# Graph attention: the logit as a plain sum plus a relu-weighted sum, weighted selectors on ScalarE, and four groups of gather buffers

### Which function is being tuned?

```python
for l in range(2):
    xj, xi = x[src], x[dst]                      # 200000 x 128
    attn_in = concatenate([xj, rf, xi], axis=-1)
    h = leaky_relu(attn_in @ A1_w[l] + A1_b[l], negative_slope=0.2)
    e = h @ A2_w[l] + A2_b[l]
    alpha = segment_softmax(e, dst, n)
    gate = sigmoid(edge_conf * G_w[l] + G_b[l])
    msg = (alpha * gate)[:, None] * ((xj @ Wv_w[l] + Wv_b[l]) * rf)
    agg = segment_sum(msg, dst, num_segments=n)
    x = relu(agg + x @ W0_w[l] + W0_b[l])
```

### Which lines change?

- Logit: with A2 folded into the tables, a term was 0.6 z plus a sign times 0.4 |z| (ScalarE's absolute value, VectorE's sign product, ScalarE's sum). Now the tables hold A2 or, where A2 is not negative, 0.2 A2, and the logit is the plain sum of z (ScalarE) plus the sum of relu(z) times 4 or -0.8 (VectorE, one instruction per step). The two engines read opposite halves of `z_ps`, and then change over.
- The edge's gate now scales the relation factors on ScalarE, and the softmax weight goes into the selector: ScalarE forms |dst - column| and then relu(weight - weight * distance). VectorE's comparison and ScalarE's scaling of the messages are gone; the messages' last column is a constant 1.
- `got` has four groups of buffers in place of two, with 16 semaphores.
- One-hots are built for 8 steps at a time: four instructions of 128x1024 in two groups in place of four of 128x512 in each. They stand at another place in VectorE's program. The sums are added in the group whose matmuls made them and not one group later.

The core of the diff:

```diff
+            done(dve.tensor_scalar(fold[:, :], C.a2_row[:, :], 0.0, -0.8, ALU.is_ge, ALU.mult))
+            done(dve.tensor_scalar(C.a2_bend[:, :], fold[:, :], -6.0, -0.8, ALU.mult, ALU.add))
...
+        row_sb = K.sb("row_sb", [P, 2, HALF, 2, P], BF16)
+        got = K.sb("got", [P, GPB, GROUP, 2, D])
+        hot = K.sb("hot", [P, 2, 4, HALF, P], BF16)
...
-                    wait_alone(pool, msg_ready, k * GPB + (g - 1), passed)
+                    wait_alone(pool, msg_ready, k * GPB + (g + 1 - GPB), passed)
...
-                        pe.wait_ge(hot_ready, grp + 1)
-                        waits(pe, msg_ready, grp - 1)
+                        if g % 2 == 0:
+                            pe.wait_ge(hot_ready, k * 2 + (g // 2 + 1))
+                        waits(pe, rel_gated, grp - 1)
+                        waits(pe, bent_summed, grp - 1)
...
+                def distances(at, g):
+                    waits(act, pair_summed, (k - 2) * (BATCH // 2) + (g - 1) % GPB * (GROUP // 2))
                     for j in range(GROUP):
+                        far = act.activation(sel[:, g % 2, j, :], C.iota_free[:, :], ACT.Abs, scale=-1.0,
+                                             bias=dstc[:, at, n:n + 1])
+                    far.then_inc(away_ready, 1)
+                def selectors(g):
+                    act.wait_ge(away_ready, (k - 2) * GPB + (g + 1))
                     for j in range(GROUP):
+                        sels = act.activation(sel[:, g % 2, j, :], sel[:, g % 2, j, :], ACT.Relu,
+                                              scale=wgt[:, par, 1, n:n + 1], bias=wgt[:, par, 0, n:n + 1])
+                    sels.then_inc(sel_ready, 1)
...
                         act.wait_ge(z_ready, k * GPB + (g + 1))
-                        act.activation(bent[:, :, :], z_ps[g % 2][:, :, 0:D], ACT.Abs).then_inc(bare_ready, 1)
                         for j in range(GROUP):
+                            if j == GROUP // 2:
+                                act.wait_ge(high_bent, k * GPB + (g + 1))
+                            total = act.activation(unread[:, 0, g % 2, j, :], z_ps[g % 2][:, j, 0:D], ACT.Copy,
                                                    accum_out=straight_sum[:, par, n:n + 1])
+                            rel = act.activation(gated_rel[:, g % 2, j, :], z_ps[g % 2][:, j, D:2 * D], ACT.Copy,
+                                                 scale=gate[:, par, n:n + 1])
+                            if j == GROUP // 2 - 1:
+                                rel.then_inc(low_read, 1)
+                        rel.then_inc(rel_gated, 1)
...
+                def bend(g, js):
+                    for j in js:
+                        total = dve.scalar_tensor_tensor(out=unread[:, 1, g % 2, j, :], in0=z_ps[g % 2][:, j, 0:D],
+                                                         scalar=0.0, in1=C.a2_bend[:, :], op0=ALU.max,
+                                                         op1=ALU.mult, accum_out=bent_sum[:, par, n:n + 1])
...
+                for g in range(GPB):
...
                     if logits:
+                        dve.wait_ge(z_ready, k * GPB + (g + 1))
+                        waits(dve, bent_summed, k * GPB + (g - 1))
+                        bend(g, (2, 3)).then_inc(high_bent, 1)
+                    if norm and g == 3:
+                        done(9)
+                        dve.tensor_scalar(diag[:, :], C.ident[0:BATCH, 0:BATCH], delta[:, 0:1], None, ALU.mult
...
+                        add_steps(g, (0, 1), place)
+                    if logits:
+                        dve.wait_ge(low_read, k * GPB + (g + 1))
+                        bend(g, (0, 1)).then_inc(bent_summed, 1)
+                        one_hots(k + g // 2, 1 - g // 2, (0, 1) if g % 2 == 0 else (2, 3))
+                    if sums:
+                        add_steps(g, (2, 3), place)
...
                     if logits:
                         weigh(g)
```

More of the change, by code:

```diff
@@ L44 @@
 GPB = BATCH // GROUP
+HALF = BATCH // 2
 SPLITS = 3
@@ L538, in relation_tables @@
         b = K.sb("b", [P, D])
[L539 removed]
+        fold = K.sb("fold", [P, D])
         tab = K.sb("tab", [P, 2, D])
@@ L807, in attention @@
         blk_acc = K.sb("blk_acc", [1, 2, BATCH], I32)
-        gate = K.sb("gate", [P, 2, 2, BATCH])
+        gate = K.sb("gate", [P, 2, BATCH])
+        first = K.sb("first", [P, 2, BATCH])
         mask = K.sb("mask", [BATCH, 2, 3, P])
@@ L811, in attention @@
         dstc = K.sb("dstc", [P, 2, BATCH])
[L812 to L816, removed]
+        row_sb = K.sb("row_sb", [P, 2, HALF, 2, P], BF16)
+        got = K.sb("got", [P, GPB, GROUP, 2, D])
+        hot = K.sb("hot", [P, 2, 4, HALF, P], BF16)
+        unread = K.sb("unread", [P, 2, 2, GROUP, D], BF16)
+        gated_rel = K.sb("gated_rel", [P, 2, GROUP, D])
         straight_sum = K.sb("straight_sum", [P, 2, BATCH])
@@ L844, in attention @@
         rows_in = [K.sem(f"rows_in{i}") for i in range(2)]
-        got_in = [K.gather_sem(C.root, f"got_in{i}") for i in range(2 * GROUP)]
+        got_in = [K.gather_sem(C.root, f"got_in{i}") for i in range(BATCH)]
         cleared = K.sem("cleared")
@@ L849, in attention @@
         z_ready = K.sem("z_ready")
+        low_read = K.sem("low_read")
+        high_bent = K.sem("high_bent")
+        rel_gated = K.sem("rel_gated")
+        bent_summed = K.sem("bent_summed")
+        away_ready = K.sem("away_ready")
         straight_summed = K.sem("straight_summed")
-        bare_ready = K.sem("bare_ready")
-        bent_ready = K.sem("bent_ready")
-        bent_summed = K.sem("bent_summed")
         logit_ready = K.sem("logit_ready")
@@ L887, in emit @@
                     waits(sp, norm_step, k * NS - 2 * NS)
-                    g = C.gate_tab[bass.ds(k - 1, 1), :, :, :].rearrange("b p f j -> (b p) f j")
-                    sp.dma_start(gate[:, q, 0, :], g[:, layer, :]).then_inc(norm_in[q], 16)
-                    sp.dma_start(gate[:, q, 1, :], g[:, 2, :]).then_inc(norm_in[q], 16)
+                    sp.dma_start(first[:, q, :], C.gate_tab[bass.ds(k - 1, 1), :, 2, :]
+                                 .rearrange("b p j -> (b p) j")).then_inc(norm_in[q], 16)
                     sp.dma_start(mask[:, q, :, :].rearrange("s f e -> s (f e)"),
@@ L896, in emit @@
                 if logits:
[L897 to L900, removed]
+                    for h in range(2):
+                        waits(sp, hot_ready, k * 2 + (h - 1))
+                        sp.dma_start(row_sb[:, h, :, :, :].rearrange("p s f e -> p (s f e)"),
+                                     over_partitions(C.row_tab[bass.ds(k * BATCH + h * HALF, HALF), :]
                                                      .rearrange("(a s) w -> a (s w)", a=1))
-                                     ).then_inc(rows_in[g % 2], 16)
-                        if norm and g == 1:
+                                     ).then_inc(rows_in[h], 16)
+                        if norm and h == 0:
                             sums_tables(k, 1 - par)
                 elif par == 0:
-                    sp.wait_ge(hot_ready, NBATCH * GPB - 1)
+                    sp.wait_ge(hot_ready, NBATCH * 2 - 1)
                     sp.dma_start(row_sb[:, 0, :, :, :].rearrange("p s f e -> p (s f e)"),
-                                 over_partitions(C.row_tab[0:GROUP, :].rearrange("(a s) w -> a (s w)", a=1))
+                                 over_partitions(C.row_tab[0:HALF, :].rearrange("(a s) w -> a (s w)", a=1))
                                  ).then_inc(rows_in[0], 16)
@@ L967, in emit @@
                             for s in range(3):
-                                pe.matmul(z_ps[g % 2][:, j, 0:D], hot[:, g % 2, 3, j, :],
+                                pe.matmul(z_ps[g % 2][:, j, 0:D], hot[:, g // 2, 3, g % 2 * GROUP + j, :],
                                           node_q[:, bass.ds(place[j] + s * D, D)],
@@ L971, in emit @@
                         for j in range(GROUP):
-                            pe.wait_ge(got_in[g % 2 * GROUP + j], k0 * (16 * GPB // 2)
-                                       + (par * GPB // 2 + g // 2 + 1) * 16)
-                            last_mm = pe.matmul(z_ps[g % 2][:, j, 0:D], C.ident[:, :], got[:, g % 2, j, 0, :],
+                            pe.wait_ge(got_in[g * GROUP + j], k * 16 + 16)
+                            last_mm = pe.matmul(z_ps[g % 2][:, j, 0:D], C.ident[:, :], got[:, g, j, 0, :],
                                                 start=False, stop=True, skip_group_check=True)
@@ L1037, in emit @@
                     if sums:
-                        scale_group(g)
+                        selectors(g)
                     if sums and g == 0:
@@ L1047, in emit @@
                         act.wait_ge(z_ready, k * GPB + (g + 1))
-                        waits(act, bent_summed, k * GPB + g)
-                        act.activation(bent[:, :, :], z_ps[g % 2][:, :, 0:D], ACT.Abs).then_inc(bare_ready, 1)
```

(167 more changed lines are left out.)

44 lines of the change are left out of this document (12 added, 32 removed).

### Where does the old version spend its time?

How to read it: one execution, slowest core, us unless ns; L and a number is a source line. 1 busy time by engine, 2 the same in 40 slices (tenths; PEclk the granted TensorE clock), 3 DMA queues, 4 the chain that set the end, 5 groups by cost and what they waited for, 6 DMA issues and landing times. The chain is left out here.

```text
span 7930.5 us, 194551 instructions
## 1 busy us (share of the span) xinstructions
PE 6038.0 (76%) x46725; PEld 5005.7 (63%) x46725; DVE 5353.8 (68%) x15840; ACT 3711.5 (47%) x19399; POOL 4926.4 (62%) x5032
## 2 busy tenths in 40 slices
PE   1589999999999958999999999996155555555554
PEld 0278888888888835888888888885133333333332
DVE  3878888888888877888888888887533333333334
ACT  0367777777777744777777777775000000000002
POOL 0066667666666614766666666663277777777771
PEclk9999999999999979999999999997555555555556
DMA  5344454445445434455445444454322222222223
GB/s 122 104 129 140 138 140 138 137 139 140 137 140 140 135 106 139 137 140 141 137 139 139 141 138 138 139 138 122 101 53 53 53 53 53 53 53 53 53 53 107
DMA packets 709911, 894.58 MB, mean 113 GB/s; under 512 B 326064, under 2 KB 455000, under 8 KB 709848
## 3 DMA queue, kind: packets, MB, share of 16 engines
q0 software_dynamic: 214032, 548.99, 25.0%
q1 hardware_dynamic: 495815, 344.88, 16.0%
HBM read 824.24 MB, written 68.91 MB: 113 GB/s over the span
## 5 line engine op out<-in xcount | busy, mean ns | idle before, releaser
L927 POOL DMA_INDIRECT a_got<-source_tab,a_index x3328 | 3323.6, 999 | 1514.0 <-issue 1002.2
L964 PE MATMUL a_z_ps<-rel_tabs,a_hot 128*128 128x256 bf16 x16640 | 2387.2, 275 | 55.6 <-DVE a_hot L1069 39.9
L1331 PE MATMUL s_sum_ps<-s_got,s_sel 128*128 128x129 f32 x3328 | 1148.2, 478 | 1125.4 <-DVE s_sel L1347 910.7
L1313 POOL DMA_INDIRECT s_got<-h_tab,s_index x1664 | 1584.4, 952 | 509.9 <-issue 434.4
L1331 PEld LDWEIGHTS s_sum_ps<-s_got,s_sel 128*128 128x128 f32 x3328 | 800.9, 318 | 1472.6 <-DVE acc L1357 705.3
L964 PEld LDWEIGHTS a_z_ps<-rel_tabs,a_hot 128*128 128x128 bf16 x16640 | 1466.6, 98 | 253.4 <-issue 64.1
L1357 DVE TENSOR_TENSOR acc<-acc,s_sum_ps 128x129 f32 x1664 | 481.9, 290 | 1332.3 <-PE s_sum_ps L1331 1215.6
L1069 DVE TENSOR_SCALAR a_hot<-a_row_sb,iota_part 128x512 bf16<-128x512 bf16 x3336 | 1234.6, 371 | 183.1 <-DMA a_row_sb<-row_tab 182.5
L974 PE MATMUL a_z_ps<-a_got,ident 128*128 128x128 f32 x6656 | 1079.0, 292 | 256.0 <-DMA a_got<-source_tab,a_index 249.0
L1015 ACT ACTIVATE a_msg<-a_msg,a_wgt 128x128 f32<-128x128 f32 x3328 | 1064.4, 403 | 155.6 <-DVE a_wgt L1139 155.6
L1101 DVE SCALAR_TENSOR_TENSOR acc<-acc,a_shrink,a_sum_ps 128x129 f32 x3328 | 1109.9, 334 | 9.3 <-DVE acc L1101 2.4
(11 more groups left out here) (194 smaller groups left out, 5218.7 us busy)
## 6 DMA issues: line engine op xcount, KB each, us to landing
a_row_sb<-row_tab SPq DMA_DIRECT2D x834, 256.0 KB
a_got<-source_tab,a_index POOLq DMA_INDIRECT x3328
s_got<-h_tab,s_index POOLq DMA_INDIRECT x1664, 2.5
source_tab<-n_out SPq DMA_DIRECT2D x196, 128.0 KB, 1.7
own_tab<-n_out SPq DMA_DIRECT2D x196, 64.0 KB, 1.5
m_own<-own_tab SPq DMA_DIRECT2D x28, 448.0 KB, 3.7
a_gate<-gate_tab SPq DMA_DIRECT2D x416, 8.0 KB
skip_tab<-l_other SPq DMA_DIRECT2D x1, 6272.0 KB
```

The source lines that it names most:

```text
L927: pool.indirect_dma_start(got[:, g % 2, j, :, :].rearrange("p f d -> p (f d)"), None, C.source_tab, bass.IndirectOffsetOnAxis(ap=index[:, ...
L964: pe.matmul(z_ps[g % 2][:, j, :], hot[:, g % 2, pack, j, :], C.rel_tabs[:, n, :, :].rearrange("p f d -> p (f d)"), start=(n == 0 and j % 2 ...
L1313: pool.indirect_dma_start(got[:, g, j, 0:D], None, C.h_tab, bass.IndirectOffsetOnAxis(ap=index[:, par, n:n + 1], axis=0)).then_inc(got_in[ ...
L1331: mm = pe.matmul(sum_ps[j // 2][:, j % 2, 0:AW], sel[:, g % 2, j, :], got[:, g, j, :], start=True, stop=True)
```

### What were the times without the change?

| | us |
|---|---|
| median of 3 runs (7898.26 to 7906.32) | 7903.31 |
| span of the profiled execution | 7930.5 |
| TensorE matmul busy | 6038.0 (76%) |
| VectorE busy | 5353.8 (68%) |
| GpSimd busy | 4926.4 (62%) |
| ScalarE busy | 3711.5 (47%) |

### What happened to the run time?

The kernel now needs 10.9% more time.

The changed kernel takes 8764.4 us (median, 8763.5 to 8767.1) against 7902.2 us before (median of four runs, the three of the table ahead among them): 1.1091 times as long, 95% interval 1.1075 to 1.1106, or 862 us more. The span of its profiled execution is 8765.1 us.

A forecast was written before the change was run, and what follows sets the result against it. Two attention groups as one closed loop: 5.15, 3.99 and about 3.1 plus 0.1 us make 12.4, or 6.2 a group against 5.78; times 832, 330 to 430 us slower. Forecast 8,290 us, 8 times in 10 between 8,080 and 8,560.

The forecast's parts named there:

- The new wait: Attention: TensorE cannot start the next group's first matmul until VectorE, after the odd group's logits, builds the second one-hots.
- The loop at full clock: Attention, two groups as one closed loop: 12.4 us, 6.2 a group against 5.78; 330 to 430 us slower over 832 groups.
- The first two terms: TensorE in the loop: even group 5.15 us (4.96 plus estimated 0.2 for small matmuls), odd group until its readers start 3.99.
- the third: VectorE in the loop: four bends at 333 ns, adds 0.67, one-hots 2 x 0.74; about 3.1 us overlapped, plus 0.1.
- GpSimd's pace before: Attention before: GpSimd sets the 5.78 us group, gathers and issue 5.0 us plus 0.58 waiting for buffers; four buffer groups remove it.
- The other side: VectorE reaches the one-hots early enough; TensorE never stands still, group 5.1 us, kernel about 7,350 us; faster had chance 0.14.
- the gather: GpSimd in each attention group: four gathers at 998 ns plus about 0.3 us of issue make 5.0 us.

### Why was the prediction wrong: the wait was found, the clock was not?

- **The main cause.** VectorE, which works in program order, builds the second pair of one-hots only after it has waited for the odd group's logits, and TensorE needs them to begin the next group. TensorE stands still twice in a batch, 2.27 and 1.54 us in the batch looked at, and after most of these pauses its clock is at half for a while. With the one-hots (and the rows they read) ahead of that wait, the changed kernel took 7700.4 us and not 8764.4 us, and the clock from 500 to 2500 us was 0.99 and not 0.91. In the kernel before, one-hots put behind the wait for the logits, and nothing else, took the time from 7928.9 to 8606.3 us.
- **The new wait: right.** The prediction said that the one-hots behind the logits would close a loop over two groups, and that this would outweigh the deeper gather buffers. The trace shows that wait as TensorE's largest, 274.5 us of 2000.
- **The loop at full clock: right in total, in part by luck.** The prediction added up two groups as TensorE's even group, its odd group until the readers start, and VectorE's bends, adds and one-hots: 5.15 + 3.99 + 3.2 us, 12.4 us or 6.2 us a group, and 8,290 us. With matmuls that only fill the wait, the clock stayed at 1.00, a group took 6.22 us and the kernel 8282.6 us. In the changed kernel one such loop ran at full clock from 1009.57 to 1021.95: 4.91 + 4.01 + 3.46 us, 12.38 us. The first two terms are right. In the third, two one-hots took 0.88 us and not 2 x 0.74, and what made up for it had no term: VectorE waited 0.51 us for sums, and TensorE started 0.25 us after the one-hots ended.
- **The step that failed.** The prediction took TensorE's 4.96 and 3.99 us from the kernel before, where TensorE hardly pauses (busy 1892 of 2000 us), and put them into a loop in which it pauses, as if the clock stayed. It names no clock at all, so it put this cost at nothing without a reason. The price is 511 us of the 862 us (8764.4 against 8282.6 us, each by its ratio to the kernel before, 1.1091 and 1.0444). That alone took the time out of the range of 8,080 to 8,560 us: without it the kernel would be near 8,253 us. The page of before held a hint: in its last quarter, where TensorE is busy five tenths, its granted clock is five tenths too.

```profile
PE   1589999999999958999999999996155555555554
...
PEclk9999999999999979999999999997555555555556
```

- **GpSimd's pace before: not shown.** GpSimd was said to set the group of 5.78 us by waiting for its two groups of buffers. The rows of before bear this out in part: from 500 to 2500 us GpSimd waited 200.9 us for the product, and TensorE 95.8 us for gathers. But no run gave the kernel before four groups. In the changed program with one-hots and rows ahead, four groups of buffers took 7700.4 us and two 8756.9 us; this says that the changed program needs four, likely because it holds a buffer longer (3.6 us on average and not 2.43 us from the first read of the logits to the end of the product).
- **The other side: right in kind, too large.** If TensorE did not stand still, the prediction said, the kernel would take 5.1 us a group and about 7,350 us; with one-hots and rows ahead it took 5.61 us and 7700.4 us. The term that was mis-sized is the gather: four at 998 ns and 0.3 us of issue became four at 1099 ns and 0.3 us, which is the 5.6 us, with GpSimd never idle otherwise. The longer mean comes from few gathers: of the 1425 that started in the stretch 89 took over 2 us.

### What carries over to other kernels?

When a change moves a producer in the program of an engine that works in order, write down which wait now stands ahead of it, and whether its consumer's next step starts that wait over; if so, add up the closed loop. Then ask what the clock of a TensorE that pauses will be: here the low clock cost 511 us, nearly as much as the pause itself, which cost about 555 us (1.0444 with the pause filled against 0.9741 with one-hots and rows ahead, of 7902 us). And when an instruction is moved earlier, move its loads earlier too: moving the one-hots alone gave 8609.2 us, with their rows 7700.4 us.

### What did the runs show of the hardware that was not expected?

- Discarded matmuls paid: 12 of them in each wait of the changed kernel raised the clock from 0.91 to 1.00 and brought it from 8764.4 to 8282.6 us.
- The length of a pause alone does not tell whether the clock falls. Pauses of 1.45 and 1.61 us in successive groups left it at 1.00 (the kernel before with its one-hots behind); in the changed kernel the matmuls right after a pause of 2.27 us ran at full speed, and those after one of 1.54 us, 12 us on, at half. From 500 to 2500 us of the changed kernel nearly all pauses of 1.5 us were followed by the half clock, and only about half of those of 2.1 to 2.3 us. What decides between them stays open.
- Some gathers that run beside wide one-hots take far longer. With one-hots and rows ahead (7700.4 us) most gathers took 0.95 us. From 500 to 2500 us 89 took over 2 us, each with one-hots beside it; of 1158 with none beside them none took over 1.7 us. Two neighbours in the timeline of that run, and VectorE's four one-hots of 128x1024 that ran beside the second:

```profile
1040.95 0.95 POOL L933 DMA_INDIRECT a_got<-source_tab,a_index  x1 [0.30 <-issue]
...
1042.20 2.62 POOL L933 DMA_INDIRECT a_got<-source_tab,a_index  x1 [0.30 <-issue]
1042.36 1.64 DVE L1085 TENSOR_SCALAR a_hot<-a_row_sb,iota_part 128x1024 bf16<-128x1024 bf16 x4
```

  The Trainium skill, page "SBUF — State Buffer", section "SBUF: two separate sides", says that GpSimd cannot write its transfers' descriptors while VectorE runs an instruction in a mode that takes both ports of the pair they share. The 2.62 us fit this (0.95 + 1.64 = 2.59), but the next time one-hots ran (1052.67) the gathers beside them took only 1.03 and 1.18 us. No run here isolates it, or shows in which mode the one-hots run.
- The accumulated sums cost a little less on VectorE than on ScalarE: the read of the accumulator is listed with 82 ns on VectorE and 211 ns on ScalarE (kernel after), but it overlaps its instruction. From one start to the next, instruction and read took 0.22 us on VectorE (1000.89 to 1001.11) and 0.27 us on ScalarE (1000.87 to 1001.14).
